# Two graph layers on one core: an earlier table load, a reordered first row group, expansions moved to VectorE and within GpSimd

## The diff under test

- ScalarE makes the constant `near_one` itself, with its first activation, as soon as the other constants are set; its table load then stands there.
- In the chain of the maximum a transpose per column replaces one of both, and one VectorE instruction goes; the exponential `g` is written straight into the features' column F, and a memset of that column and the test of the spread leave the setup.
- The first row group: ScalarE does `row_sum(4)` ahead of the exponentials; no zeros are counted in the first two chunks (their pieces join the late checks, 62 instead of 60); the first quad is kept ahead of the zeros of the third chunk; VectorE's checks come after a quad's weights.
- At the joint VectorE expands items (0, 5), (0, 7), (0, 10) and (1, 2) into two buffers that share the place of `blk`; GpSimd also takes (2, 14); ScalarE's `layer0_out` stands two items of the second group later.
- GpSimd expands item (5, 15) ahead of the output of group 3; the late checks are distributed anew; in the last half, the projection of the first half stands after 16 tiles of the second half.
- The general path is rewritten with shorter loops; it is not run.

```diff
-        blk = sb("blk", [P, RING, SUPER])
+        with nc.sbuf_tensor("wide_blk", [P, DVE_BUFS, EXP_TILES, SUPER], F32R) as wide_blk:
+            pass
+        blk = sb("blk", [P, RING, SUPER])
...
 def act_early(u, c):
+            if isinstance(u, int) and u == 0 and c < SLOTS:
+                return ()
             return (2,)
...
-            return (30, 33, 37, 44, 52, 60, 60, 60)[w]
+            return (30, 32, 35, 41, 48, 56, 62, 62)[w]
...
-            return e in ((6, 13) if u < FIRST else (7, 15))
+            return e in ((6, 13, 14) if u == FIRST - 1 else (6, 13) if u < FIRST else (7, 15))
+        def by_dve(u, e):
+            return (u, e) in ((0, 5), (0, 7), (0, 10), (1, 2))
...
 TensorE
-            pe.transpose(tb[0:2, 1, 0:P], smax[:, 0:2], eye[:]).then_inc(smax_T, 1)
+            for n in range(2):
+                pe.wait_ge(smax_col, n + 1)
+                pe.transpose(tb[0:1, 1, n * P:(n + 1) * P], smax[:, n:n + 1], eye[:]).then_inc(smax_T, 1)
...
-            convolve(U - 1, 0, late_turn, half=1)
+            convolve(U - 1, 0, JB // 2, half=1)
...
             project(U - 1, (U - 1) % 2, half=0)
-            convolve(U - 1, late_turn, JB, half=1)
+            convolve(U - 1, JB // 2, JB, half=1)
...
 ScalarE
-            act.wait_ge(const_set, 5)
+            act.wait_ge(const_set, 4)
+            act.activation(near_one[:], ones_col[:], ACT.Copy, scale=-NEAR_ONE).then_inc(near_set, 1)
             keep_xT(0)
...
             row_sum(3)
+            row_sum(TILES)
             act.wait_ge(s_prep, 1)
             act.activation(q_col[:], s_col[:, 1, :], ACT.Exp, scale=1.0 - SLOPE).then_inc(exps, 1)
-            act.activation(g_col, s_col[:, 1, :], ACT.Exp, scale=SLOPE).then_inc(exps, 1)
+            act.wait_ge(s_prep, 2)
+            act.activation(feat[:, :, F:F + 1].rearrange("p t o -> p (t o)"), s_col[:, 1, :], ACT.Exp, scale=SLOPE).then_inc(exps, 1)
...
-            count_zeros(0, 0)
-            for n in range(TILES, LEAD * PPQ):
+            for n in range(TILES + 1, LEAD * PPQ):
                 row_sum(n)
-            count_zeros(0, 1)
...
                             row_sum(n + a)
+                        if u == 0 and q == 0:
+                            keep(u, q)
                         count_zeros(n // PIECES, n // TILES % CH)
-                    keep(u, q)
+                    if u > 0 or q > 0:
+                        keep(u, q)
...
             weigh(U - 1)
-            for e in range(5, 12):
+            for e in range(5, LATE_Y // EXP_TILES):
                 expand(0, e)
+            for e in range(0, 2):
+                expand(1, e)
             layer0_out(U - 1)
-            for e in range(12, LATE_Y // EXP_TILES):
-                expand(0, e)
-            expand(1, 0)
+            for e in range(2, 5):
+                expand(1, e)
             scale_y(U - 1)
...
 GpSimd
-            after_out = [[(4, 7)], [(4, 15)], [(5, 7)], [(5, 15), (6, 7)], [(6, 15), (7, 7)], [(7, 15)], []]
+            after_out = [[(4, 7)], [(4, 15)], [(5, 7), (5, 15)], [(6, 7)], [(6, 15), (7, 7)], [(7, 15)], []]
...
 VectorE
-            dve.tensor_reduce(smax1[:, 0:1], tb[0:2, 1, 0:P], AX_X, ALU.max).then_inc(smax_one, 1)
-            dve.tensor_scalar(smax1[:, 2:4], eye[0:2, 0:2], smax1[:, 0:1], None, ALU.mult).then_inc(smax_one, 1)
+            dve.tensor_reduce(smax1[:, 0:2], tb[0:1, 1, 0:2 * P].rearrange("o (k p) -> o k p", k=2), AX_X, ALU.max
+                              ).then_inc(smax_one, 1)
...
-            dve.tensor_scalar(bad[:, U * EARLY:U * EARLY + 1], smax[:, 2:3], smax[:, 3:4], SPREAD, ALU.add, ALU.is_gt
-                              ).then_inc(s_prep, 1)
-            dve.memset(feat[:, :, F:F + 1], 1.0).then_inc(s_prep, 1)
...
+            def expand(u, e):
+                freed_by = used_by(item(u, e))
+                dve.wait_ge(kept, (u + 1) * QUADS)
+                if freed_by is None:
+                    dve.wait_ge(mm_done, STEPS)
+                else:
+                    dve.wait_ge(wide_used, freed_by + 1)
+                bits, to = bytes_of(u, e)
+                dve.tensor_copy(to, bits).then_inc(wide_dve, 1)
+
             denominators(w, 1)
             degrees(w, 1)
             dve.wait_ge(mm_done, STEPS)
+            expand(0, 5)
+            expand(0, 7)
+            expand(0, 10)
             residual(w)
             moments(w)
+            expand(1, 2)
             layer0_shift(w)
             late_checks(0, 7)
```

More of the change, by code:

```diff
@@ L32 @@
 POOL_BUFS = 2
+DVE_BUFS = 2
 EXP_TILES = 2
@@ L86, in build_general @@
         xT = mask[:]
-        blk = sb("blk", [P, 2, SUPER])
+        blk = sb("blk", [P, SUPER])
+        stage = sb("stage", [P, SUPER])
+        x_tile = sb("x_tile", [P, P])
         eye = sb("eye", [P, P])
@@ L212, in tensor @@
                 pe.matmul(acc[:, 0, 0:2], w0T[:], a_sb[:], start=True, stop=True).then_inc(wa_ready, 1)
[L213 to L219, removed]
-                pe.wait_ge(wa_sb, 2)
-                pe.wait_ge(xT_sb, GROUPS)
@@ L222, in tensor @@
[L222 to L225, removed]
-                              ).then_inc(s2_ready, 1)
[L227 to L231, removed]
@@ L232, in tensor @@
-                pe.wait_ge(feat_sb, T)
-                def aggregate(n, src, features):
-                    def turn(g):
+                pe.wait_ge(wa_sb, 2)
+                with pe.Fori(0, T) as t:
+                    pe.wait_ge(x_staged, t + 1)
+                    pe.transpose(tb[:, 0, 0:P], stage[:, 0:P], eye[:]).then_inc(xT_ready, 1)
+                    pe.wait_ge(xT_sb, t + 1)
+                    pe.matmul(acc[:, 0, 0:FE], x_tile[:], w0[:], start=True, stop=True).then_inc(feat_ready, 1)
+                    pe.wait_ge(feat_sb, t + 1)
@@ L237, in turn, with aggregate, group @@
+                with pe.Fori(0, GROUPS) as g:
+                    pe.matmul(tb[:, 0, :], wa2[:], xT[:, bass.ds(g * SUPER, SUPER)], start=True, stop=True
+                              ).then_inc(s2_ready, 1)
+                    pe.wait_ge(s2_sb, g + 1)
+                def aggregate(n, features):
+                    def group(g, first):
+                        pe.wait_ge(staged, n * GROUPS + g + 1)
                         for a in range(G):
-                            last = pe.transpose(tb[:, g % 2, a * P:(a + 1) * P],
-                                                src[:, (g * G + a) * P:(g * G + a + 1) * P], eye[:])
+                            last = pe.transpose(tb[:, 0, a * P:(a + 1) * P], stage[:, a * P:(a + 1) * P], eye[:])
@@ L240, in turn @@
                         last.then_inc(turned, 1)
[L242 to L245, removed]
                         pe.wait_ge(copied, n * GROUPS + g + 1)
                         for a in range(G):
-                            last = pe.matmul(acc[:, 0, 0:F], blk[:, g % 2, a * P:(a + 1) * P], features[:, g * G + a, 0:F],
-                                             start=(g == 0 and a == 0), stop=(g == GROUPS - 1 and a == G - 1))
+                            last = pe.matmul(acc[:, 0, 0:F], blk[:, a * P:(a + 1) * P], one(features, g * G + a)[:, 0:F],
+                                             start=(first and a == 0), stop=True, skip_group_check=True)
@@ L250, in aggregate @@
                         last.then_inc(multiplied, 1)
+                    group(0, True)
+                    with pe.Fori(1, GROUPS) as g:
+                        group(g, False)
                 with pe.Fori(0, T) as t:
[L253 to L258, removed]
+                    aggregate(t, feat)
@@ L259, in convolve @@
+                pe.wait_ge(y_ready, T)
+                with pe.Fori(0, T) as t:
+                    pe.wait_ge(o_room, t + 1)
+                    aggregate(t + T, y)
                     pe.wait_ge(h_sb, t + 1)
@@ L276, in copy_groups @@
                         act.wait_ge(turned, n * GROUPS + g + 1)
-                        if g >= 2:
-                            act.wait_ge(multiplied, n * GROUPS + g - 1)
-                        act.copy(blk[:, g % 2, :], tb[:, g % 2, :]).then_inc(copied, 1)
+                        if g >= 1:
+                            act.wait_ge(multiplied, n * GROUPS + g)
+                        act.copy(blk[:], tb[:, 0, :]).then_inc(copied, 1)
                 with act.Fori(0, T) as t:
@@ L307, in gpsimd, with stage_rows @@
                 pool.wait_ge(const_set, 2)
+                pool.wait_ge(x_in, 16)
+                pool.tensor_tensor(stage[:, 0:P], x_sb[:, 0, :], zeros[:], ALU.add).then_inc(x_staged, 1)
+                with pool.Fori(1, T) as t:
+                    pool.wait_ge(xT_ready, t)
+                    pool.tensor_tensor(stage[:, 0:P], one(x_sb, t), zeros[:], ALU.add).then_inc(x_staged, 1)
+                def stage_rows(n, src):
+                    for g in range(GROUPS):
+                        if g >= 1:
+                            pool.wait_ge(turned, n * GROUPS + g)
```

(64 more changed lines are left out.)

64 lines of the change are left out of this document (32 added, 32 removed).

## The program it belongs to

```python
def reference(x, adj, W0, a, W1):
    Wh = x @ W0
    e = leaky_relu((Wh @ a[:128])[:, None] + (Wh @ a[128:])[None, :], 0.2)
    att = softmax(where(adj > 0, e, -9e15), axis=1)
    x = layernorm(x + elu(att @ Wh))
    d = adj.sum(axis=1) ** -0.5
    x = layernorm(x + ((adj * d[:, None] * d[None, :]) @ x) @ W1.T)
    return x
```

## The kernel as it stood

| | before |
|---|---|
| time, median of 3 runs | 427.46 us (426.26 to 427.48) |
| profiled execution: its own time, its span | 426.7 us, 424.8 us |
| PE busy | 405.8 us, 96% of the span |
| ACT busy | 363.3 us, 86% |
| DVE busy | 361.3 us, 85% |
| POOL busy | 126.3 us, 30% |
| chain that ended last: PE, DVE, ACT, issue, POOL | 75%, 10%, 8%, 4%, 2% |

### One profiled run, no edit

How to read it: one execution, slowest core, us unless ns; L and a number is a source line. 1 busy time by engine, 2 the same in 40 slices (tenths; PEclk the granted TensorE clock), 3 DMA queues, 4 the chain that set the end, 5 groups by cost and what they waited for, 6 DMA issues and landing times.

```text
span 424.8 us, 8688 instructions
## 1 busy us (share of the span) xinstructions
PE 405.8 (96%) x3071; PEld 379.8 (89%) x3071; DVE 361.3 (85%) x721; ACT 363.3 (86%) x635; POOL 126.3 (30%) x132
## 2 busy tenths in 40 slices
PE   8888999999999999999999999998999999999992
PEld 7778999999999999999999999996688787778892
DVE  2697889999999999999999999953999989999823
ACT  2789988999999999999999799569998978987970
POOL 0080002122022022022022023034153149786661
PEclk9969999999999999999999999999999999999998
DMA  8969996989989989979979877028999999998310
GB/s 282 414 211 357 364 311 214 319 244 354 321 238 360 289 261 364 318 229 367 311 229 366 309 246 277 2 96 317 388 373 395 331 356 303 318 340 316 133 52 29
DMA packets 35131, 120.01 MB, mean 283 GB/s; under 512 B 4018, under 2 KB 4692, under 8 KB 34836
## 3 DMA queue, kind: packets, MB, share of 16 engines
q1 hardware_dynamic: 32112, 110.64, 74.5%
q0 software_dynamic: 2496, 8.65, 5.3%
q10 hardware_dynamic: 484, 0.21, 0.2%
HBM read 111.08 MB, written 8.40 MB: 281 GB/s over the span
## 4 chain that ended last, share of the span: by engine, by line
PE 75%; DVE 10%; ACT 8%; issue 4%; POOL 2%; DVEq 0%; ACTq 0%; POOLq 0%
PE acc L935 47%; PE acc L976 17%; PE tb L858 6%; DVE marks L1336 4%; ACT wide L1174 3%; DVE blk L1439 2%; PE acc L870 2%; ACT adj L1045 1%; PE tb L989 1%; POOL blk L1301 1%; PE tb L877 1%; PE tb L848 1%; ACT zmarks L1056 1%; DVE stats L1512 1%; DVE he L1590 1%
## 5 line engine op out<-in xcount | busy, mean ns | idle before, releaser
L935 PE MATMUL acc<-feat,blk 128*128 128x129 f32 x2048 | 242.0, 277 | 1.4 <-DVE blk L1439 1.3
L935 PEld LDWEIGHTS acc<-feat,blk 128*128 128x128 f32 x2048 | 236.0, 193 | 2.3 <-ACT adjT L1099 1.0
L1439 DVE SCALAR_TENSOR_TENSOR blk<-r_row,q_col,tb 128x512 f32<-128x512 f32 x256 | 181.7, 740 | 17.4 <-PE acc L935 10.2
L976 PE MATMUL acc<-wide,y_sb 128*128 128x512 f32 (+1 forms) x552 | 117.7, 371 | 3.0 <-ACT wide L1174 2.9
L1174 ACT CAST wide<-adjT 128x1024 fp32r<-128x1024 uint8 x112 | 109.0, 1045 | 13.1 <-PE acc L976 13.1
L976 PEld LDWEIGHTS acc<-wide,y_sb 128*128 128x128 f32 x552 | 93.4, 189 | 24.1 <-ACT wide L1174 8.5
L1045 ACT ACTIVATE adj<-chunk 128x1024 uint8<-128x1024 f32 x96 | 100.3, 1047 | 0.0
L1106 ACT COPY adjT<-tb 128x512 int32<-128x512 int32 x64 | 36.0, 575 | 24.0 <-DVE blk L1439 24.0
L1336 DVE SCALAR_TENSOR_TENSOR marks<-feat 128x1024 uint8<-128x1024 f32 x36 | 48.7, 1352 | 3.3 <-DMA feat<-in_adj 0.2
L1336 DVE SCALAR_TENSOR_TENSOR marks<-chunk 128x1024 uint8<-128x1024 f32 x36 | 50.7, 1408 | 0.0
L858 PE MATMUL tb<-eye,adj 128*128 128x128 f32 x256 | 38.4, 273 | 1.8 <-ACT adjT L1106 1.5
(11 more groups left out here) (106 smaller groups left out, 261.4 us busy)
## 6 DMA issues: line engine op xcount, KB each, us to landing
chunk<-in_adj SPq DMA_DIRECT2D x128, 512.0 KB, 5.4
feat<-in_adj SPq DMA_DIRECT2D x36, 512.0 KB, 5.7
adj<-in_adj SPq DMA_DIRECT2D x24, 512.0 KB, 5.8
y_scratch<-yp POOLq DMA_DIRECT2D x8, 512.0 KB, 7.8
adjT<-in_x SPq DMA_DIRECT2D x8, 256.0 KB, 5.8
x<-in_x SPq DMA_DIRECT2D x8, 256.0 KB, 6.4
x_scratch<-x POOLq DMA_DIRECT2D x8, 256.0 KB, 2.9
y_sb<-y_scratch SPq DMA_DIRECT2D x1, 2048.0 KB, 7.7
```

The lines of the kernel that those rows point to most:

```text
L935: last = pe.matmul(sums[:, a // 2, a % 2, :], blk[:, k % RING, a * P:(a + 1) * P], feat[:, k, 0:F + 1], start=(k == 0 and a % 2 == 0), sto ...
L976: last = pe.matmul(acc[:, bank, rows], y_sb[:, t, part, :], wide_at(n, half)[:, t % group, :], start=(t == 0 and part == 0), stop=(t == JB ...
L1439: dve.scalar_tensor_tensor(blk[:, k % RING, :], r_row[:, par, :], q_col[:, k:k + 1], tb_byte[:, k // QUAD % BANKS, :, k % QUAD], ALU.max, ...
```

## Timing with the edit

Change in run time: -1.4%.

The changed kernel takes 421.3 us (median of 4 runs, 419.79 to 421.9) against 426.91 us (426.26 to 427.48) for the kernel before on the same chip: a ratio of 0.9864 with a 95% interval of 0.9831 to 0.9897, or 5.6 us less.

What follows compares the result with a forecast made beforehand. TensorE was taken to set the time in both layers, busy 209.4 of 210 us; start 2.5, joint 2.2, late 0.9 and last half 0.2 sum to 5.8 us, from 427.5 to 421.7 us, range 419.6 to 424.6.

Steps and rivals of the forecast that it cites:

- Joint: Where the layers meet: VectorE takes four expansions that cost ScalarE's time, some 4 us in all; should return about 2.2 us.
- Start: Kernel start: earlier table load and shorter maximum chain about 1 us, TensorE's idle time ahead of first quad 1.5; together 2.5.
- Late: Second layer: GpSimd's expansion queued ahead of an output, not behind it, no longer holds TensorE about 1 us; returns 0.9 us.
- the strongest way to a slower end: Second layer: VectorE's residuals pushed back about 7 us, TensorE waits, GpSimd's outputs slip; 429 us, slower by over 0.3% 0.06.
- the swap of products in the last half: Last half of the second layer: products change order, which gives perhaps 0.2 us.
- The premise: Both layers: TensorE sets the time, so a delay of its first quads is never made up and what they win is kept.
- End: End of the kernel: the shorter loops of a branch that isn't taken give nothing.

## Review

### Why the prediction was right in its sum and wrong in three terms

The time was forecast as 421.7 us and came out at 421.3, and the mechanism that carries most of it held. The main cause of the 5.6 us is that waits of TensorE, which is busy for 209.4 of 210 us between 60 and 270 us and for 69.5 of 70 between 330 and 400, were taken away at three places: 2.5 us at the joint of the layers, 1.4 us by the end of the start, 1.0 us late in the second layer. But that the sum came out so close is luck: in the trace the start gave 1.1 us less than forecast, VectorE's lateness cost 1.5 us, and the end gave 1.5 us that had been put at nothing.

- **Joint: right.** Forecast: 2.2 us by four expansions on VectorE, because ScalarE interrupts its own for the end of the first layer. From the first product of the second layer to the first projection 55.6 us passed before and 53.1 after; with VectorE's expansions taken away again, and with them GpSimd's added item and ScalarE's new order, it was 55.65 us, with ScalarE named as releaser of the returned waits. Measured 2.5 us, for the three together. The four expansions were put at some 4 us and took 4.2, though not at the price assumed: 0.68 to 0.70 us each where GpSimd did not hold them up, 1.13 and 1.73 where it did. The forecast called VectorE free for most of that stretch; in the kernel before it is busy for 6.38 of the 10 us behind 290, and its long gap, of 6.56 us, ends at 292.1. What is left at the joint is a wait of 1.03 us for the load of `y`, which was hidden behind ScalarE's.
- **Start: mis-sized, 1.4 us instead of 2.5.** The forecast put 1 us on the earlier table load and the shorter chain of the maximum, and these did bring VectorE to its first scaling 0.86 us earlier, of which the 0.4 us ahead of the first product of the features lie within the spread of executions. The step that failed was to take that lead as TensorE's: nothing was said of the scaling itself, which now began 0.13 us behind GpSimd's and lasted 1.46 us instead of 0.69. The memset whose loss was counted as a gain had held GpSimd back until VectorE's scaling stood next. TensorE's first product came 0.1 us earlier. With GpSimd made to wait for VectorE, the scaling took 0.68 us and the first product came 0.8 us earlier still, 0.2 of them by an earlier start of that execution.
- **Start: the idle time went, but not for the reason given alone.** The 1.54 us for which TensorE waited for the first kept quad are gone (1.3 us net, as the first quad's products took 0.4 us more in this execution). How much of it counts depends on how long these products take: in two executions of the kernel before, products and wait together were 7.74 and 7.75 us (6.20 and 1.54, 6.60 and 1.15), and without the wait what is left is the products, 6.12 and 6.59 us in two executions of the changed kernel. The forecast credited two dropped zero counts and a reordered copy. With these put back, the wait did not return; with the first row sum of the second chunk put back too, it did (2.01 us). That row sum now runs ahead of the exponentials, where ScalarE had waited 1.73 us for VectorE in the kernel before, and it would have been enough.
- **Late: right in the wait, wrong in the balance.** An expansion on GpSimd queued behind an output held TensorE for 0.82 us, and queued ahead of that output it no longer does; the stretch became 1.0 us shorter (forecast 0.9). This is read from the traces, as no run took this edit back alone. But the danger that the forecast named as the strongest way to a slower end, residuals of VectorE pushed back by its four expansions and two more late checks, came true in a small form. TensorE lost 0.6 us ahead of the projection of group 2, 0.47 of them waiting for VectorE's residual, and the end, where the swap of products in the last half was put at a gain of 0.2 us, lost 0.9: VectorE's last operation came 4.39 us behind the last projection instead of 3.48. Without the edits at the joint it came 3.24 us behind it; with VectorE's expansions kept and the two checks taken back instead, 3.24 us as well. Both of these kernels keep the swap, so the swap seems good for the 0.2 us where VectorE is in time, and either relief is enough for that. The loss is 1.5 us in this trace and no more: VectorE's first residual of the second layer began at 343.38 us, 0.8 us later than before (the slower end was forecast from 7 us), while TensorE was 4 us ahead, and TensorE waited for it only once. In a second execution of the changed kernel the two losses are 0.3 and 1.3 us, without that wait.
- **The premise, that what TensorE's first quads win is kept, held here but not in general.** The 1.4 us won by the end of the start were 1.5 at the first product of the second layer. With GpSimd made to wait for VectorE's scaling, a lead of 2.2 us over the changed kernel was still 2.2 us there and 0.9 us at the first projection, because TensorE then waited a second time, 1.03 us, for a load of `y`.
- **End: forecast nothing, got up to 1.5 us.** "The shorter loops of a branch that isn't taken give nothing" failed. From the end of VectorE's last operation to the end of the span 4.16 us passed before and 2.68 after; with the old general path in the changed kernel 3.25, with the short one in the kernel before 2.52. All seven traces with the short path have 2.4 to 2.7 us, but only two have the long one. The whole times show it only weakly (the kernel before with the short path alone: 0.1% less, between 0.3% less and 0.1% more), so 0.6 to 1.6 us is what the traces say and not what the medians prove.

The Trainium skill, page "Runtime: NRT & Kernel Launch", section "Instruction fetch mechanics", bears on the last point: a taken branch whose target lies outside the loaded window makes a stall, as the target's block has to be fetched. By that rule the jump over the general path may cost a fetch at the very end. The traces agree as far as they go: with the long path one queue of instruction loads still moved two packets behind 414 us, with the short one none. That this load is what the end waits for, and which engine's it is, is not shown.

### What to carry to other kernels

Where an engine gets its data earlier, look at what else now starts at the same moment: a lead is only worth what is left after the next operation that meets another engine's. A wait that an edit takes out may have ordered two engines, as the memset did here: ask who starts first without it. When several edits aim at one wait, undo them one by one; the one that suffices may be the cheapest, and here the others had a price later (two more late checks). Code behind a branch at the end of a kernel may not be free even if it never runs: with the shorter body the end was 0.6 to 1.6 us shorter in the traces, though the medians don't resolve it.

### What the runs showed of the hardware

VectorE and GpSimd held each other up, operation by operation. The first scaling on VectorE took 0.68 to 0.70 us when it began first and 1.45 to 1.46 when it began 0.13 to 0.14 us behind GpSimd's first, which took 1.04 us; an expansion on VectorE took 0.69 us when it began ahead of a GpSimd operation (at 294.01 and 294.19 us) and 1.73 us begun 0.13 us behind a GpSimd operation of 1.30 us. It goes the other way too: in the kernel before, GpSimd's first scaling began 0.14 us behind VectorE's and took 1.46 us. The excess is each time the rest of the other engine's operation, less some 0.13 us: 0.77 us of 0.91, 1.04 of 1.17, and 0.42 of 0.55 (the last against the 1.04 us that GpSimd needs for four columns fewer). The Trainium skill, page "SBUF — State Buffer", section "SBUF: two separate sides", states this as an exclusive lock, for a VectorE operation in a two-port mode or with two SBUF inputs: whoever starts first has the shared port pair for the whole instruction. The scaling, which has two SBUF inputs, agrees with it; the expansion has one, and the trace shows by its time alone that it falls under the rule.

The first quad of the first group took from 5.13 to 6.60 us for the same 32 products. TensorE had waited ahead of it (1.23 and 1.05 us in the changed kernel), and its clock was then granted at 0.5 (1.2 GHz); how long it stayed there differed. The stretches 24 to 26, 26 to 28 and 28 to 30 us of the changed kernel:

```profile
24.00:26.00 2.00, 2.00 (x11) 2.00 (x11) 2.00 (x4) 2.00 (x5) 2.00 (x2) 0.50 0.08 30
26.00:28.00 2.00, 2.00 (x11) 2.00 (x10) 2.00 (x3) 2.00 (x5) 2.00 (x2) 0.50 0.00 0
28.00:30.00 2.00, 2.00 (x14) 2.00 (x13) 1.56 (x3) 2.00 (x5) 1.24 (x1) 0.65 0.66 117
```

and with VectorE's first scaling alone, GpSimd waiting for it:

```profile
24.00:26.00 2.00, 2.00 (x14) 2.00 (x13) 2.00 (x4) 2.00 (x5) 2.00 (x2) 0.61 0.12 46
26.00:28.00 2.00, 2.00 (x21) 2.00 (x20) 1.98 (x4) 2.00 (x5) 2.00 (x2) 1.00 0.44 86
```

The clock column is the one behind the engines. In the second the full clock (2.4 GHz) is there nearly 4 us earlier (an estimate from the means of 0.61 and 0.65), and the quad is 1.46 us shorter. It cannot be put down to the first product's 0.8 us: with the zeros and the row sum of the first group as before, the first product began at 24.24 us and the quad took only 5.45 us. Why the clock rose when it did stays open, and with it some 1.4 us of the gain at the start of that run.
